# Three batches of heads for the kernel tables, and another order of TensorE's first products

### Which function is being tuned?

```python
# conditioning: H, N, B, L = 32, 64, 128, 512
dtA = (-exp(log_A_real) + 1j * A_imag) * exp(log_dt)[:, None]
K = 2 * einsum('hn,hnl->hl', Cc * (exp(dtA) - 1) / A, exp(dtA[:, :, None] * arange(L))).real
y = irfft(rfft(x * mask, 2 * L) * rfft(K, 2 * L))[..., :L] + x * mask * D[:, None]
y = y * mask
# feed-forward on y, experts active = 4 of 16, rank 8
out = y @ W_base.T + b_base
z = einsum('bth,erh->bter', y, lora_A[active])
alpha = softmax(log(prior + 1e-12) + (y @ router_W.T + router_b)[..., active])
out += einsum('bteo,bte->bto', einsum('bter,eor->bteo', z, lora_B[active]) * 2.0, alpha)
return x + out
```

### What does the change do?

The heads go in three batches, 0 to 7, 8 to 19 and 20 to 31, and the third one's tables are made in steps 4 to 9; the tables of the first eight heads are finished by VectorE in two halves of four. `MIDDLE` goes, and GpSimd makes the third batch's coarse angles. The written-out steps are now twelve. TensorE does the products with `la` and `rw` ahead of the first K products, without the warm-ups between them; the ten early warm-ups and the two within the first convolution go, and fourteen stand in one row behind the K products. The first tile is loaded by one DMA instead of two, and the low part of its remainder is made ahead of the second batch's fine angles. The late K products go to another bank, in two groups, and are stored in two.

```diff
 G = H // GH
-BATCHES = ((0, 8), (8, H))
-MIDDLE = 19
+BATCHES = ((0, 8), (8, 20), (20, H))
 ET, E, R = 16, 4, 8
...
 LORA_K = 3 * E * R + 2
-WARM_UP, FILL, EARLY = 8, 2, 10
+WARM_UP = 14
 FAR0 = 6
...
         far_ps = pick_ps[:, 0:2 * P].rearrange("p (a n) -> p a n", a=2)
-        late_k_ps = pick_ps[:, 0:(G - 2) * FINE].rearrange("p (g b) -> p g b", b=FINE)
+        late_k_ps = zt_ps[:, P:P + (G - 2) * FINE].rearrange("p (g b) -> p g b", b=FINE)
         pick_a_ps = ffn_ps[:, 0, 0, 0:J * (E * R + E)].rearrange("p (j n) -> p j n", j=J)
...
         k_done, k_ready = sem("k_done"), sem("k_ready")
-        k_stored = [sem(f"k_stored{n}") for n in range(3)]
+        k_stored = [sem(f"k_stored{n}") for n in range(4)]
         coarse_ready, late_coarse_ready = sem("coarse_ready"), sem("late_coarse_ready")
-        first_block_loaded, first_block_hi, first_block_lo = (
-            sem("first_block_loaded"), sem("first_block_hi"), sem("first_block_lo"))
+        first_block_hi, first_block_lo = sem("first_block_hi"), sem("first_block_lo")
         pick_ready, picked, pick_used = sem("pick_ready"), sem("picked"), sem("pick_used")
...
-        LOOP = (3, 15)
+        LOOP = (6, 15)
...
-            row = kpad[0:1, :]
             for g in range(2):
...
-            def store_late_k():
-                sp.wait_ge(k_ready, 3)
+            def store_late_k(n):
+                first, last = BATCHES[n]
+                sp.wait_ge(k_ready, n + 2)
                 for h in range(GH):
-                    rows = kpad[2 * GH + h::GH, P:].rearrange("g (a b) -> a g b", b=FINE)
-                    sp.dma_start(rows, k_sb[h * COARSE:(h + 1) * COARSE, 2:, :]).then_inc(k_stored[2], 16)
+                    rows = kpad[first + h:last:GH, P:].rearrange("g (a b) -> a g b", b=FINE)
+                    sp.dma_start(rows, k_sb[h * COARSE:(h + 1) * COARSE, first // GH:last // GH, :]).then_inc(k_stored[n + 1], 16)
...
             sp.wait_ge(k_stored[0], 16)
-            sp.dma_start(t_raw[:, 0, 0:P], bass.AP(row.tensor, row.offset + 1, [[1, P], [1, P]])).then_inc(
-                first_block_loaded, 16)
-            sp.dma_start(t_raw[:, 0, P:], bass.AP(row.tensor, row.offset + 1 + P, [[1, P], [1, L - P]])).then_inc(
-                t_loaded[0], 16)
+            load_t(0, 0)
             load_t(1, 1)
...
                         sp.wait_ge(k_stored[1], 16)
+                    if not inner and s == 6:
+                        sp.wait_ge(k_stored[2], 16 * GH)
                     if inner:
-                        sp.wait_ge(k_stored[2], 16 * GH)
+                        sp.wait_ge(k_stored[3], 16 * GH)
                     load_t(s + 2, p)
...
                 if not inner and s == 5:
-                    store_late_k()
+                    store_late_k(1)
+                if not inner and s == 10:
+                    store_late_k(2)
                 if here(s - 3, inner):
...
                         pool.wait_ge(pool_step, done)
-                    if first and w == 16:
-                        pool.wait_ge(first_block_lo, 1)
+                    if first == BATCHES[1][0] and w == 16:
+                        pool.wait_ge(t_lo_ready, 1)
                     by = amp[:, sides, first:last, w:w + 1].broadcast_to([P, sides.stop - sides.start, last - first, top - w - 1])
...
             done = decays(*BATCHES[1], done, (4, 8, 16))
-            pool.wait_ge(t_lo_ready, 1)
-            coarse_turns(slice(MIDDLE, H), done).then_inc(late_coarse_ready, 1)
-            done += 1
             pool.wait_ge(t_lo_ready, 2)
+            pool_done = [done]
...
                 split_t(h, p)
+                if not inner and h == 4:
+                    coarse_turns(slice(*BATCHES[2]), pool_done[0]).then_inc(late_coarse_ready, 1)
+                    pool_done[0] += 1
+                if not inner and h == 5:
+                    pool_done[0] = decays(*BATCHES[2], pool_done[0], (1, 2, 4))
+                if not inner and h == 6:
+                    pool_done[0] = decays(*BATCHES[2], pool_done[0], (8, 16))
...
             A.activation(lora_b[LORA_K - 2:LORA_K, :], b_raw[LORA_K - 2:LORA_K, :], ACT.Copy).then_inc(lora_b_hi, 1)
-            coarse_angles(BATCHES[1][0], MIDDLE - 4)
+            coarse_angles(8, 14)
             act.wait_ge(picked, 3)
             A.activation(w_hi[:, :, L:], pick_a_ps, ACT.Copy).then_inc(w_hi_ready, 1)
-            coarse_angles(MIDDLE - 4, MIDDLE)
-            act.wait_ge(first_block_loaded, 16)
+            coarse_angles(14, 16)
+            act.wait_ge(t_loaded[0], 16)
             A.activation(t_hi[:, 0, 0:P], t_raw[:, 0, 0:P], ACT.Copy).then_inc(first_block_hi, 1)
-            act.wait_ge(t_loaded[0], 16)
             A.activation(t_hi[:, 0, P:], t_raw[:, 0, P:], ACT.Copy).then_inc(t_hi_ready, 1)
+            coarse_angles(16, 18)
             split_t(1, 1, 16)
+            coarse_angles(18, 20)
...
                     split(h)
+                if not inner and s == 1:
+                    fine_sines(1)
+                    coarse_sines(1)
                 h = s - 2
...
                     split(s + 1)
+                if not inner and s == 7:
+                    fine_sines(2)
+                    coarse_sines(2)
...
                     nc.scalar.activation(c_hi[:, p], conv_ps[:, p], ACT.Copy).then_inc(c_hi_ready, 1)
-                if not inner and s == 0:
-                    fine_sines(1)
-                if not inner and s == 1:
-                    coarse_sines(1)
...
-            late = slice(*BATCHES[1])
-            def late_k_out():
-                dve.wait_ge(k_done, 3)
-                V.tensor_tensor(k_sb[:, 2:], late_k_ps, d_lag0[:, 2:], ALU.add).then_inc(k_ready, 1)
+            late, third = slice(*BATCHES[1]), slice(*BATCHES[2])
+            def late_k_out(n):
+                groups = slice(BATCHES[n][0] // GH, BATCHES[n][1] // GH)
+                dve.wait_ge(k_done, n + 2)
+                V.tensor_tensor(k_sb[:, groups], late_k_ps[:, groups.start - 2:groups.stop - 2], d_lag0[:, groups],
+                                ALU.add).then_inc(k_ready, 1)
...
             dve.wait_ge(sin_ready, 1)
-            t_f = did(fine_rotate(hs))
+            front, back = slice(0, GH), slice(GH, 2 * GH)
+            dve.wait_ge(d_loaded, 16)
+            dve.wait_ge(len_loaded, 16)
+            t_f = did(fine_rotate(front))
             dve.wait_ge(sin_ready, 2)
             dve.wait_ge(amp_c_ready, 1)
-            coarse_side(hs).then_inc(table_ready, 1)
+            coarse_side(front).then_inc(table_ready, 1)
             after(t_f)
-            t_f = did(fine_join(hs))
+            t_f = did(fine_join(front))
             after(t_f)
-            fine_side(hs).then_inc(table_ready, 1)
-            dve.wait_ge(len_loaded, 16)
+            fine_side(front).then_inc(table_ready, 1)
+            t_f = did(fine_rotate(back))
+            coarse_side(back).then_inc(table_ready, 1)
+            after(t_f)
+            t_f = did(fine_join(back))
+            dve.wait_ge(k_done, 1)
+            V.tensor_tensor(k_sb[:, 0], first_k_ps[0], d_lag0[:, 0], ALU.add).then_inc(k_ready, 1)
+            after(t_f)
+            fine_side(back).then_inc(table_ready, 1)
             V.tensor_tensor(mask[:, :, :], len_i[:, :].rearrange("p (o b) -> p o b", o=1).broadcast_to([P, J, B]),
...
                             ALU.is_gt).then_inc(mask_ready, 1)
-            dve.wait_ge(d_loaded, 16)
-            for g in range(2):
-                dve.wait_ge(k_done, g + 1)
-                V.tensor_tensor(k_sb[:, g], first_k_ps[g], d_lag0[:, g], ALU.add).then_inc(k_ready, 1)
+            dve.wait_ge(k_done, 2)
+            V.tensor_tensor(k_sb[:, 1], first_k_ps[1], d_lag0[:, 1], ALU.add).then_inc(k_ready, 1)
             dve.wait_ge(u_hi_ready, 1)
...
             V.tensor_tensor(t_lo[:, 0, 0:P], t_raw[:, 0, 0:P], t_hi[:, 0, 0:P].bitcast(f32), ALU.subtract).then_inc(first_block_lo, 1)
+            dve.wait_ge(t_hi_ready, 1)
+            V.tensor_tensor(t_lo[:, 0, P:], t_raw[:, 0, P:], t_hi[:, 0, P:].bitcast(f32), ALU.subtract).then_inc(t_lo_ready, 1)
             t_f = did(fine_turns(late))
...
             after(t_f)
-            t_f = did(fine_whole(late))
-            dve.wait_ge(t_hi_ready, 1)
-            V.tensor_tensor(t_lo[:, 0, P:], t_raw[:, 0, P:], t_hi[:, 0, P:].bitcast(f32), ALU.subtract).then_inc(t_lo_ready, 1)
-            after(t_f)
-            fine_rest(late).then_inc(ang_ready, 1)
+            table_step = [did(fine_whole(late))]
...
                         V.tensor_tensor(t_lo[:, 1], t_raw[:, 1], t_hi[:, 1].bitcast(f32), ALU.subtract).then_inc(t_lo_ready, 1)
-                    if not inner and s == 1:
-                        after(table_step[0])
-                        coarse_rest(late).then_inc(ang_ready, 1)
                     if not inner and s == 2:
...
                         fine_side(late).then_inc(table_ready, 1)
+                        table_step[0] = did(fine_turns(third))
```

(63 more changed lines are left out.)

### What does the profiler show before the change?

The page is one execution under the profiler, slowest core; times in us unless marked ns, Lnnn a source line. Parts: engine busy times, 40 slices in busy tenths (PEclk is TensorE's granted clock), DMA queues, the critical chain, the costliest instruction groups (busy, mean ns, idle before and its releaser), DMA issues.

```text
span 196.8 us, 4605 instructions
## 1 busy us (share of the span) xinstructions
PE 183.9 (93%) x1336; PEld 174.1 (88%) x1336; DVE 140.9 (72%) x417; ACT 98.4 (50%) x293; POOL 94.0 (48%) x97
## 2 busy tenths in 40 slices
PE   0499899899999999999999999999999999999992
PEld 0368789799999999999999999999999999999981
DVE  4999997877566766667777666676666666667753
ACT  2779467455436544444445555445545544444330
POOL 5549474955244544555555555444444444555000
PEclk9999999999999999999999999999999999999999
DMA  3810484484288767675666566666666665643332
GB/s 112 308 82 14 151 263 114 127 258 153 68 270 281 242 193 218 179 219 170 219 189 199 187 213 205 194 190 202 213 213 213 207 208 184 217 145 107 108 110 107
DMA packets 21093, 35.68 MB, mean 181 GB/s; under 512 B 3498, under 2 KB 4554, under 8 KB 20956
## 3 DMA queue, kind: packets, MB, share of 16 engines
q1 hardware_dynamic: 21084, 35.57, 57.9%
HBM read 27.09 MB, written 8.47 MB: 181 GB/s over the span
## 4 chain that ended last, share of the span: by engine, by line
PE 76%; DVE 17%; ACT 2%; issue 2%; DMA 1%; DVEq 0%
PE ffn_ps L931 45%; PE conv_ps L917 23%; PE ffn_ps L950 4%; DVE w_lo L730 2%; PE zt_ps L941 2%; PE pick_ps L912 2%; DVE conv_ps L802 1%; DVE ang_c L594 1%; DMA modes<-modes_in 1%; DVE o_sb L762 1%; DVE ex_q L564 1%; ACT L498 1%; DVE sin_f L691 1%; DVE sin_f L688 1%; ACT c_hi L523 1%
## 5 line engine op out<-in xcount | busy, mean ns | idle before, releaser
L931 PE MATMUL ffn_ps<-w_hi,c_hi 128*128 128x256 f32 (+1 forms) x256 | 78.4, 306 | 0.7 <-DVE o_sb L762 0.7
L387 POOL TENSOR_TENSOR u_split<-u_raw,u_split 128x512 fp32r<-128x512 f32 x31 | 41.0, 1322 | 75.2 <-ACT u_split L440 75.2
L931 PE MATMUL ffn_ps<-w_hi,c_lo 128*128 128x256 f32 (+1 forms) x256 | 74.0, 289 | 0.0
L931 PE MATMUL ffn_ps<-w_lo,c_hi 128*128 128x256 f32 (+1 forms) x256 | 73.8, 288 | 0.0
L931 PEld LDWEIGHTS ffn_ps<-w_hi,c_hi 128*128 128x128 f32 x256 | 48.1, 188 | 1.2 <-issue 1.0
L931 PEld LDWEIGHTS ffn_ps<-w_lo,c_hi 128*128 128x128 f32 x256 | 48.4, 189 | 0.0
L931 PEld LDWEIGHTS ffn_ps<-w_hi,c_lo 128*128 128x128 f32 x256 | 48.2, 188 | 0.0
L823 DVE TENSOR_TENSOR c_lo<-conv_ps,c_hi 128x512 fp32r<-128x512 f32 x32 | 22.1, 691 | 29.4 <-ACT c_hi L523 29.4
L391 POOL TENSOR_TENSOR t_lo<-t_raw,t_hi 128x512 fp32r<-128x512 f32 x30 | 40.0, 1335 | 0.6 <-ACT t_hi L444 0.6
L917 PE MATMUL conv_ps<-u_split,t_hi 128*128 128x512 f32 (+2 forms) x196 | 38.9, 335 | 0.0
L917 PEld LDWEIGHTS conv_ps<-u_split,t_hi 128*128 128x128 f32 x196 | 31.8, 189 | 2.8
(11 more groups left out here) (140 smaller groups left out, 205.9 us busy)
## 6 DMA issues: line engine op xcount, KB each, us to landing
u_raw<-u_in SPq DMA_DIRECT2D x32, 256.0 KB, 3.4
x_sb<-x_in SPq DMA_DIRECT2D x32, 256.0 KB, 3.0
t_raw<-kpad SPq DMA_DIRECT2D x31, 256.0 KB, 3.7
out<-o_sb SPq DMA_DIRECT2D x31, 256.0 KB, 2.1
w_raw<-wt_in SPq DMA_DIRECT2D x1, 1024.0 KB, 5.5
lb<-lb_in SPq DMA_DIRECT2D x1, 256.0 KB
la<-la_in SPq DMA_DIRECT2D x1, 256.0 KB
out<-o_sb SPq DMA_DIRECT2D x2, 128.0 KB, 1.8
```

The lines of the kernel that those rows point to most:

```text
L387: P_.tensor_tensor(u_lo[:, p], u_raw[:, p], u_hi[:, p].bitcast(f32), ALU.subtract).then_inc(u_lo_ready, 1)
L931: mm = nc.tensor.matmul(ffn_ps[:, p, bank, 0:cols.stop - cols.start], cc[:, p, j * P:(j + 1) * P], w[:, j, cols], start=(n == 0 and j == 0 ...
```

### How long did it take before?

| | before |
|---|---|
| median of 3 runs | 198.57 us (198.42 to 198.62) |
| time of the profiled execution | 198.56 us |
| its span in the trace | 196.80 us |
| TensorE busy | 183.9 us (93%) |
| VectorE busy | 140.9 us (72%) |
| ScalarE busy | 98.4 us (50%) |
| GpSimd busy | 94.0 us (48%) |
| TensorE busy, 0 to 21 us | 13.5 of 21.0 us |
| TensorE busy, 21 to 41.5 us | 19.1 of 20.5 us |
| TensorE busy, 41.5 to 183 us | 141.5 of 141.5 us |
| its last wait before the steady part | 0.27 us, for VectorE's `o_sb` (L762), until 37.92 us |
| one steady step (53.1 to 58.3 us, 58.3 to 63.5 us) | 5.20 us |

### What was expected?

TensorE, almost without a gap from about 38 us, was taken as the bound, with VectorE leading until then. Sum: 198.6 - 1.1 - 0.7 + 0.3 + 0.1 = 197.2 us, 8 times in 10 between 196.3 and 198.3.

### What happened to the run time?

Slower: a run takes 1.3% more time than it did.

| | before | after |
|---|---|---|
| median | 198.59 us (198.42 to 199.12, 4 runs) | 201.19 us (201.03 to 201.93, 4 runs) |
| ratio after / before | | 1.0133, 95% interval 1.0101 to 1.0165 |
| time of the profiled execution | 198.56 us | 201.03 us |
| its span | 196.8 us | 199.1 us |
| TensorE busy | 183.9 us | 183.9 us |

The account below looks back on a forecast made before the run.

Parts of the forecast that it names:

- The low part of the tile goes first, and the first convolution ends about 1.1 us earlier: Start: VectorE makes the first Toeplitz tile's low part before the fine angles; first convolution ends about 1.1 us earlier.
- The 0.8 us of extra VectorE work ahead of the weights: Start: the first eight heads' tables in two halves add four small VectorE instructions, estimated at 0.8 us.
- Halving the batch removes the waits up to step 3, worth 0.7 us more: Up to step 3: table instructions for 12 heads instead of 24 remove TensorE's 0.27 us wait and most slack, 0.7 us.
- The third batch comes where VectorE has slack in each step of 5.2 us: Steps 4 to 10: VectorE and ScalarE have slack for the third batch's work in each step of 5.2 us.
- Two table exchanges of 1.28 us, of which 0.3 us reaches TensorE: Third batch's sines between exponentials: ScalarE's table is exchanged twice more, 1.28 us each; 0.3 us reaches TensorE.
- the slower rate: Start: fourteen warm-ups in one row would take 6.8 us from about 15.5 us; the rate was expected to rise within them.
- The early warm-ups go, and what is left of a late clock costs 0.1 us: TensorE's start: ten early warm-ups go, fourteen stand in one row; the remaining cost of a slow rate is 0.1 us.
- The way to a slower result: First convolutions at low rate, exchanges delaying transposes of steps 7 and 8: 199.6 us; chance of slower 0.12.

### Why was the prediction wrong?

The forecast was 197.2 us, a gain of 1.4 us. Measured were 201.19 us against 198.59 us, ratio 1.0133.

**The main cause.** Five of VectorE's table instructions ran while GpSimd was splitting the next head into high and low parts, and VectorE stood still in each of them until GpSimd's instruction was over: 1.45 to 1.53 us in place of 0.34 to 0.56 us. Four were put there by the change, and the fifth kept its place while GpSimd's split came sooner. All five stand on VectorE ahead of the residual, the mask and the low parts that TensorE waits for. With GpSimd made to wait for the five, and no other edit, the kernel took 197.61 us, faster than before (ratio 0.9949, 0.9918 to 0.9980). That is 1.8% of the time, more than the whole loss of 1.3%. The kernel then lies near the 197.2 us of the forecast, in part by luck: the gains of the start and of step 3 and the price of the table exchanges were all larger than forecast, and the third works against the first two.

The Trainium skill, SBUF — State Buffer, section "Who interferes with whom", states that a VectorE instruction with two SBUF inputs contends with a GpSimd one that reads SBUF, that `tensor_scalar` can in its two-port mode, and that whoever issues first holds the shared pair for its whole instruction. The trace agrees: the `TENSOR_SCALAR` and `TENSOR_TENSOR` rows on SBUF alone took 1.45 us and more behind a split, and `o_sb`, with one input in PSUM, took its usual 0.68 us.

Point by point:

- *The low part of the tile goes first, and the first convolution ends about 1.1 us earlier.* Right in kind and size: step 1 starts 1.22 us earlier. The 0.8 us of extra VectorE work ahead of the weights was too much: the weights' four low-part instructions began 0.23 us later and took 3.83 us instead of 4.71 us, so they ended sooner than before.
- *Halving the batch removes the waits up to step 3, worth 0.7 us more.* Wrong, and the first half of the failure. The second batch's `coarse_rest` was moved to stand right behind `coarse_whole`, which follows `c_lo` of step 0, and GpSimd's split of head 2 came to lie over both; they took 1.45 and 1.53 us for 12 heads, against 0.55 and 1.80 us for 24. The forecast scaled lengths by the number of heads and did not look at what GpSimd does at that moment. The trace before gave the sign: the same 128x768 shape took 0.95 us at 23.56 us and 1.80 us at 27.49 us, behind a split of 27.18 us. Step 2 went from 5.31 to 6.54 us and gave back all that had been gained. With GpSimd waiting for all five, steps 2 and 3 took 5.30 and 5.39 us, against 5.31 and 6.42 us before: the saving that was forecast is there, and larger.
- *The third batch comes where VectorE has slack in each step of 5.2 us.* This is the step that failed most. There was slack in the sum, but the place of three instructions was behind `c_lo`, with GpSimd in its split, and their 1.45 to 1.47 us went into the chain of `o_sb`, exponential, `z_rows`, mask and late K. Steps 5, 6 and 9 took 5.93, 5.62 and 6.38 us, against 5.2 to 5.4 us before. With only these three moved in front of `c_lo` the kernel took 199.03 us, 1.0% less; with all in its place and GpSimd made to wait for the three it took 199.26 us.
- *Two table exchanges of 1.28 us, of which 0.3 us reaches TensorE.* The mechanism was right, the size too small: with the two sines replaced by plain copies, which need no exchange, steps 7 and 8 were 0.57 us shorter together, and the kernel took 200.32 us, 0.9 us less. Of that, 0.37 us came in step 9, behind one of VectorE's stops.
- *The early warm-ups go, and what is left of a late clock costs 0.1 us.* Right: the fourteen warm-ups took 4.81 us, less than the 6.8 us of the slower rate, and ended 0.87 us before the first tile was there. With the old start put back the kernel took 204.29 us, because the clock fell to half for 6.8 us. The Trainium skill, TensorE: Matmul & The Clock Gate, section "What's actually happening", states that activity releases the throttle; in that run the granted clock went down again while the engine was issuing products, idle for no more than 0.48 us at a time.
- *The way to a slower result* was named as a low clock and late exchanges. Neither was the main mechanism. The granted clock stayed at 1.00, and six 128x384 products of the first convolution took 0.93 us, against 0.92 us before. The exchanges were the smaller part. That VectorE could be stopped by GpSimd was not among the ways.

### What carries over to other kernels?

It is cured by a place between GpSimd's instructions or by letting GpSimd wait, if it has slack: for each of the three instructions of the third batch, a GpSimd start about 0.5 us later saved 1.1 us on VectorE, and for the second batch's two together a start 1.5 us later saved 2.1 us.

### What did the runs show of the hardware?

- A blocked VectorE instruction ends after GpSimd's by nearly its whole length alone. Those of 0.34 to 0.36 us ended 0.22 or 0.23 us after (47.89 us against 47.67 us, 54.24 against 54.01, 71.23 against 71.01), the one of 0.55 us ended 0.42 us after (28.69 against 28.27), and in the kernel before the one of 0.95 us ended 0.82 us after (29.29 against 28.47). So a stop of about 1 us came on instructions of 0.35 us alone as on one of 0.55 us.
- The waiting goes the other way too. GpSimd's split at 25.23 us started 0.02 us behind a VectorE instruction with two inputs in SBUF (25.21 us, 0.55 us), and it took 1.68 us in place of 1.29 us.
- At the start of an execution the granted clock alone does not tell TensorE's rate. The kernel before ran ten warm-ups in 4.86 us from 9.37 us and ten in 2.56 us from 18.66 us, and the granted clock is 1.00 in both stretches.
- The granted clock of TensorE can fall from 1.00 to 0.50 soon after a row of ten full warm-ups. With the old start put back they ended at 14.09 us, it was 0.50 from 16.8 to 23.6 us, and the mean clock was 0.974 to 0.981 in all four executions. Ahead of the fall TensorE had waited 0.48 us between two groups of K products and then run the la and rw products with two warm-ups between each. The kernel before has nearly this order, with a wait of 0.19 us ahead of its K products and none between them, and its granted clock stays at 1.00. That the gap decides it was not tried.
